# Norms, routing and scatter of a mixture of experts in chunks of four tiles, and expert weights copied by three engines

### What does this kernel compute?

```python
def _L0_attn_ref(resid_pre, ...):
    ...
    attn_out = jnp.einsum('bqhk,hkd->bqd', z, W_O) + b_O
    resid_mid = resid_pre + attn_out
    return resid_mid + _layernorm(resid_mid, ln2_w, ln2_b)

def _L0_ffn_ref(x, Wr, br, W1, b1, W2, b2):      # 2048 tokens of 128, 16 experts of 256
    xt = x.reshape(-1, d)
    probs = jax.nn.softmax(xt @ Wr + br, axis=-1)
    w, idx = jax.lax.top_k(probs, 2)
    w = w / jnp.clip(jnp.sum(w, axis=-1, keepdims=True), 1e-09)
    comb = jnp.zeros((T, E)).at[jnp.arange(T)[:, None], idx].add(w)
    h = jax.nn.gelu(jnp.einsum('td,edh->teh', xt, W1) + b1, approximate=False)
    o = jnp.einsum('teh,eho->teo', h, W2) + b2
    return (xt + jnp.einsum('teo,te->to', o, comb)).reshape(*token_shape, d)

# whole program, x of shape (8, 256, 128)
x = _layernorm(x + _L0_attn_ref(x, ...))
x = _layernorm(x + _L0_ffn_ref(x, ...))
x = _layernorm(x + _L1_attn_ref(x, ...))
x = _layernorm(x + _L1_ffn_ref(x, ...))
```

### What does the change do?

Norms, router logits, choice of experts, positions and scatter now go chunk by chunk on all engines. The position in an expert's rows is accumulated by small matmuls over the chunks so far, and the choice is made on the logits ahead of the softmax, which moves behind it. In the expert loop POOL copies W1 and b1 of each tile, and ACT (odd tiles) and DVE (even tiles) copy W2 and b2; b2 is added as DVE takes the result out of PSUM. Each engine loads an expert's or row's register inside the loop, just before its use. The transposed combination weights and the matmuls of b2 fall away.

```diff
+            sp_.dma_start(w2all[:, :, KE, :], A["L0_ffn_b2"].rearrange("e d -> (e d)").partition_broadcast(P)
+                          .rearrange("p (e d) -> p e d", e=NE)).then_inc(d_w, 16)
 
             sp_.wait_ge(d_route, MAPPED)
-            rows_of = [sp_.value_load(tile_row[0:1, j:j + 1]) for j in range(TILES)]
             sp_.wait_ge(d_sent, 2 * NT * 16)
 
             def fetch(j):
+                row = sp_.value_load(tile_row[0:1, j:j + 1])
                 if j >= XB:
                     sp_.wait_ge(d_tr, j - XB + 1)
-                sp_.dma_start(xtile[j % XB], xd[bass.ds(rows_of[j], P), :]).then_inc(x_tile[j % XB], 16)
...
-            for q in range(NC + 1):
-                if q < NC:
-                    pool.wait_ge(c_mid, q + 1)
-                    pool.tensor_tensor(uC[q % 2], mid[q % 2], x0[:, q * CH:(q + 1) * CH, :], ALU.add).then_inc(c_u, 1)
-                    pool.wait_ge(c_var, c_count(q, 0))
-                    ln_rstd(q, 0)
-                if q >= 1:
-                    pool.wait_ge(c_var, c_count(q - 1, 1))
-                    ln_rstd(q - 1, 1)
-
-            pool.wait_ge(d_route, PLACED)
+            def residual(c):
+                pool.wait_ge(c_mid, c + 1)
+                pool.tensor_tensor(uC[c % 2], mid[c % 2], x0[:, c * CH:(c + 1) * CH, :], ALU.add).then_inc(c_u, 1)
+
+            def mid_rstd(c):
+                pool.wait_ge(c_var, 2 * c + 1)
+                ln_rstd(c, 0)
+
+            def post_rstd(c):
+                pool.wait_ge(c_var, 2 * c + 2)
+                ln_rstd(c, 1)
+
+            def send(c, t0, n):
+                pool.wait_ge(d_route, placed(c))
+                for t in range(c * CH + t0, c * CH + t0 + n):
+                    for k in range(2):
+                        pool.indirect_dma_start(out=xd, out_offset=bass.IndirectOffsetOnAxis(ap=sloti[:, k, t:t + 1], axis=0),
+                                                in_=acc[:, t, :], in_offset=None).then_inc(d_sent, 16)
+
+            residual(0)
+            mid_rstd(0)
+            post_rstd(0)
+            residual(1)
+            mid_rstd(1)
+            post_rstd(1)
             pool.wait_ge(d_fill, SLOTS * 16)
-            for t in range(NT):
-                for k in range(2):
-                    pool.indirect_dma_start(out=xd, out_offset=bass.IndirectOffsetOnAxis(ap=sloti[:, k, t:t + 1], axis=0),
-                                            in_=acc[:, t, :], in_offset=None).then_inc(d_sent, 16)
+            send(0, 0, 2)
+            residual(2)
+            mid_rstd(2)
+            send(0, 2, 2)
+            post_rstd(2)
+            send(1, 0, 2)
+            residual(3)
+            mid_rstd(3)
+            send(1, 2, 2)
+            post_rstd(3)
+            send(2, 0, CH)
+            send(3, 0, CH)
+
+            def first_weights(j):
+                expert = pool.value_load(tile_ei[0:1, j:j + 1])
+                if j >= 3:
+                    pool.wait_ge(d_g, j - 2)
+                pool.tensor_copy(w1s[j % 3], w1all[:, bass.ds(expert, 1), :].rearrange("p a n -> p (a n)")
+                                 ).then_inc(d_w1s, 1)
+
+            pool.wait_ge(d_route, MAPPED)
+            pool.wait_ge(d_b1, 1)
+            pool.wait_ge(d_w, 4 * 16)
+            for j in range(TILES):
+                first_weights(j)
...
+            turned_out_x1(0)
+            doubled(0)
+            turned_out_x1(1)
+            doubled(1)
+            turned_out_x1(2)
             act.wait_ge(c_o, NC)
             act.activation(w1all[:, :, HE:WROW], vec[:, R_B1:R_B1 + NE * KE].rearrange("p (e k) -> p e k", k=KE),
                            ACT.Copy).then_inc(d_b1, 1)
-            for c in range(NC):
-                act.wait_ge(c_xtps, c + 1)
-                act.activation(xT[:, c * CH * P:(c + 1) * CH * P], bank(4 + c % 2), ACT.Copy).then_inc(c_xt, 1)
+            doubled(2)
+            turned_out_x1(3)
+            doubled(3)
...
+            def second_weights(j):
+                expert = act.value_load(tile_ei[0:1, j:j + 1])
+                if j >= 4:
+                    act.wait_ge(d_out, j - 3)
+                act.activation(w2s[j % 4], w2all[:, bass.ds(expert, 1), :, :].rearrange("p a k n -> p (a k n)"), ACT.Copy)
...
+            act.wait_ge(d_w, 4 * 16)
             for j in range(TILES):
+                if not of_dve(j):
+                    second_weights(j)
                 gelu(j)
...
-                turn_x1(c)
-                if c:
-                    logits(c - 1)
-            logits(NC - 1)
...
+            def rank(c):
+
+                blocks = CH + (c == NC - 1)
+                ranks = bank(c % 2)[:, 0:blocks * NE].rearrange("p (t e) -> p t e", e=NE)
+                if c < 2:
+                    pe.wait_ge(vec_ready, VEC_TURNED)
+                else:
+                    pe.wait_ge(d_route, placed(c - 2))
+                pe.matmul(ranks, ones[:], ebase_share[:].unsqueeze(1).to_broadcast([P, blocks, NE]), start=True, stop=False,
+                          skip_group_check=True)
+                for t in range(c * CH):
+                    pe.matmul(ranks, ones[:], sel[:, t, :].unsqueeze(1).to_broadcast([P, blocks, NE]), start=False, stop=False,
+                              skip_group_check=True)
+                pe.wait_ge(d_route, selected(c))
                 for t in range(CH):
+                    if t + 1 < blocks:
+                        pe.matmul(ranks[:, t + 1:blocks, :], ones[:],
+                                  sel[:, c * CH + t, :].unsqueeze(1).to_broadcast([P, blocks - t - 1, NE]), start=False,
+                                  stop=False, skip_group_check=True)
+                pe.matmul(ranks[:, 0:CH, :], lower[:], chunk(sel, c), start=False, stop=True,
+                          skip_group_check=True).then_inc(d_rank, 1)
+
+            attn_out0(2, 0, 1)
+            turn_x1(0)
+            logits(0)
+            attn_out0(2, 1, 1)
+            rank(0)
+            attn_out0(2, 2, 2)
+            turn_x1(1)
+            logits(1)
+            attn_out0(3, 0, 1)
+            rank(1)
+            attn_out0(3, 1, 3)
+            turn_x1(2)
+            logits(2)
+            rank(2)
+            turn_x1(3)
+            logits(3)
+            rank(3)
+            pe.wait_ge(d_tiles, 1)
+            for k in range(2):
+                mm = pe.matmul(bank(2)[0:1, k * P:k * P + TILES], tile_col[:, k:k + 1], ident[:, 0:TILES],
+                               start=True, stop=True)
+            mm.then_inc(d_rank, 1)
 
...
             def up(j):
+                pe.wait_ge(d_w1s, j + 1)
                 pe.wait_ge(d_xT, j + 1)
...
-                                   w2all[:, bass.ds(experts[j], 1), kt, :], start=(kt == 0), stop=(kt == KE - 1))
+                                   w2s[j % 4][:, kt * D:(kt + 1) * D], start=(kt == 0), stop=(kt == KE - 1))
...
+            def select(c):
+                dve.wait_ge(c_lg, c + 1)
+                dve.tensor_tensor(chunk(lg, c), bank(2 + c % 2)[:, 0:CH * NE].rearrange("p (t e) -> p t e", t=CH),
+                                  br[:].unsqueeze(1).to_broadcast([P, CH, NE]), ALU.add)
+                dve.drain()
+                for t in range(c * CH, (c + 1) * CH):
+                    dve.max(m8[:, t, :], lg[:, t, :])
+                dve.drain()
+                dve.tensor_copy(chunk(top2, c)[:, :, 0:2], chunk(m8, c)[:, :, 0:2])
+                dve.drain()
+                for t in range(c * CH, (c + 1) * CH):
+                    dve.match_replace(rest[:, t, :], top2[:, t, :], lg[:, t, :], ABSENT)
+                dve.drain()
+                dve.tensor_tensor(chunk(sel, c), chunk(rest, c), chunk(lg, c), ALU.not_equal)
+                dve.drain().then_inc(d_route, 1)
...
+            def place(c):
+                dve.wait_ge(d_rank, c + 1)
+                dve.tensor_tensor(chunk(pos, c), bank(c % 2)[:, 0:CH * NE].rearrange("p (t e) -> p t e", t=CH), chunk(sel, c),
+                                  ALU.mult)
+                dve.drain()
+                first, second = chunk(slotf[:, 0, :], c), chunk(slotf[:, 1, :], c)
+                dve.tensor_reduce(first, chunk(pos, c), AX.X, ALU.max)
+                dve.tensor_reduce(second, chunk(pos, c), AX.X, ALU.add)
+                dve.drain()
+                dve.tensor_copy(chunk(sloti[:, 0, :], c), first)
+                dve.tensor_tensor(second, second, first, ALU.subtract)
+                dve.drain()
+                dve.tensor_copy(chunk(sloti[:, 1, :], c), second)
+                dve.drain().then_inc(d_route, 1)
+
             mid_stats(0)
-            for c in range(NC):
-                if c + 1 < NC:
-                    mid_stats(c + 1)
-                if c >= 1:
-                    post_apply(c - 1)
-                post_stats(c)
-            post_apply(NC - 1)
-
-            bc = lambda v: v.unsqueeze(2).to_broadcast([P, NT, NE])
+            post_stats(0)
+            post_apply(0)
+            mid_stats(1)
```

(183 more changed lines are left out.)

110 lines of the change are left out of this document (24 added, 86 removed).

### What did one profiled run look like?

The page is one execution under the profiler, slowest core; times in us unless marked ns, Lnnn a source line. Parts: engine busy times, 40 slices in busy tenths (PEclk is TensorE's granted clock), DMA queues, the critical chain, the costliest instruction groups (busy, mean ns, idle before and its releaser), DMA issues.

```text
span 1036.4 us, 21996 instructions
## 1 busy us (share of the span) xinstructions
PE 819.2 (79%) x6366; PEld 600.3 (58%) x6366; DVE 660.8 (64%) x1968; ACT 586.9 (57%) x1793; POOL 511.1 (49%) x567
## 2 busy tenths in 40 slices
PE   3599999999998422894546357999989999998883
PEld 2477777777778412794345124666656676666662
DVE  5277777777756670463454246877767877887654
ACT  2287888788740100352233126878868788886650
POOL 4154444444433247003652267777757777776511
PEclk9999999999999655898567569999989999999997
DMA  7534344444400501332100000000000000000001
GB/s 151 178 144 154 144 152 147 149 149 147 152 9 2 162 26 51 89 109 67 34 23 8 11 0 1 2 2 1 2 31 10 10 20 0 0 2 1 11 2 30
DMA packets 62189, 61.86 MB, mean 60 GB/s; under 512 B 13996, under 2 KB 50351, under 8 KB 62127
## 3 DMA queue, kind: packets, MB, share of 16 engines
q1 hardware_dynamic: 60078, 56.91, 16.8%
q0 software_dynamic: 2048, 4.20, 1.4%
HBM read 16.51 MB, written 23.00 MB: 38 GB/s over the span
## 4 chain that ended last, share of the span: by engine, by line
PE 58%; DVE 10%; POOL 9%; issue 8%; ACT 8%; SPq 3%; DVEq 2%; DMA 1%; PEld 1%; POOLq 1%; PEldq 0%; ACTq 0%
PE psum L1314 6%; PE psum L1060 5%; PE psum L1083 5%; PE psum L1093 5%; PE psum L1104 5%; PE psum L1073 4%; ACT scratch L962 3%; PE psum L1328 3%; PE psum L1372 3%; POOL big L677 3%; POOL routed_in L668 3%; PE psum L1434 3%; PE psum L1224 3%; PE psum L1394 2%; PE psum L1215 2%
## 5 line engine op out<-in xcount | busy, mean ns | idle before, releaser
L623 POOL TENSOR_TENSOR scratch<-scratch 128x256 f32<-128x256 f32 (+1 forms) x128 | 105.7, 826 | 151.9 <-DVE scratch L1542 147.3
L962 ACT ACTIVATE scratch<-psum,scratch 128x128 f32<-128x128 f32 x256 | 113.8, 458 | 44.8 <-DVE scratch L1885 43.0
L826 ACT ACTIVATE scratch<-psum,scratch 128x256 f32<-128x256 f32 x256 | 117.7, 472 | 8.2 <-DVE scratch L1560 8.0
L728 POOL TENSOR_TENSOR big<-big 128x512 f32<-128x512 f32 x64 | 81.8, 1277 | 77.2 <-DVE big L1866 77.2
L737 POOL TENSOR_TENSOR scratch<-scratch,mhalf 128x16 f32<-128x16 f32 x32 | 93.0, 2905 | 18.0 <-DVE scratch L1872 18.0
L1314 PE MATMUL psum<-wqkv,scratch 128*128 128x512 f32 x128 | 73.9, 661 | 19.9 <-DVE big L1866 15.0
L1857 DVE TENSOR_REDUCE scratch<-big 128x8 f32<-128x512 f32 x64 | 43.8, 684 | 61.1 <-ACT big L936 60.9
L1060 PE MATMUL psum<-scratch 128*128 128x256 f32 x256 | 67.9, 389 | 9.3 <-DMA scratch<-xT 8.2
L677 POOL DMA_INDIRECT big<-routed_out,backi x32 | 31.2, 976 | 74.9 <-DMA routed_out<-scratch 66.3
L816 ACT ACTIVATE scratch<-psum,scratch 128x256 f32<-128x256 f32 x64 | 30.3, 473 | 64.6 <-PE psum L1060 64.4
L936 ACT ACTIVATE big<-psum 128x512 f32<-128x512 f32 x64 | 38.5, 601 | 47.0 <-PE psum L1314 47.0
(11 more groups left out here) (275 smaller groups left out, 2225.1 us busy)
## 6 DMA issues: line engine op xcount, KB each, us to landing
routed_in<-zfill SPq DMA_DIRECT2D x64, 256.0 KB, 2.2
scratch<-w_qkv SPq DMA_DIRECT2D x64, 193.0 KB, 2.1
scratch<-xT SPq DMA_DIRECT2D x64, 128.0 KB, 2.1
scratch<-routed_in SPq DMA_DIRECT2D x47, 64.0 KB, 1.8
routed_out<-scratch SPq DMA_DIRECT2D x47, 64.0 KB, 1.6
big<-in_L_ffn_W SPq DMA_DIRECT2D x1, 2048.0 KB, 8.2
wqkv<-in_L_ffn_wqkv SPq DMA_DIRECT2D x2, 512.0 KB
out<-stream SPq DMA_DIRECT2D x4, 256.0 KB, 2.3
```

Source lines behind the costliest of these rows:

```text
L623: pool.tensor_tensor(y, y, rs[s][:, t, :].unsqueeze(2).to_broadcast([P, 2, n]), ALU.mult).then_inc(b_p, 1)
L728: pool.tensor_tensor(qk[s][t][:, j * INNER:(j + 1) * INNER], t1[i % 2], t2[i % 2], ALU.add).then_inc(f_add, 1)
L826: last = act.activation(pr[s][:, t, h, :], scores_of(s)[:, h, t * S:(t + 1) * S], ACT.Exp, bias=nb[s][:, 2 * t + h:2 * t + h + 1], accum_o ...
L962: last = act.activation(p1[k][:, h, t, :], bank(h)[:, t * P:(t + 1) * P], ACT.Exp, bias=nb1[k][:, h, t:t + 1], scale=rq8[s][:, t, 2 * a + ...
```

### How long did it take before?

| quantity | value |
|---|---|
| median of 3 executions | 1038.69 us (1038.59 to 1041.56) |
| profiled execution, its own time | 1038.18 us |
| its span in the trace | 1036.4 us |
| PE busy | 819.2 us (79%) |
| DVE busy | 660.8 us (64%) |
| ACT busy | 586.9 us (57%) |
| POOL busy | 511.1 us (49%) |

### What was predicted before the run?

It took a serial chain of norms, routing and POOL's scatters between the attentions, and PE in the expert loop, as the bounds: 1038.7 - 23 (overlap) + 4 (loop waits), about 1020 us, range 1008 to 1033.

### What happened to the run time?

Change in run time: -2.3%.

The kernel took 1013.45 us (median of 10 runs, 1009.42 to 1017.43) against 1038.64 us before: a ratio of 0.9773, 95% interval 0.9748 to 0.9798, or 25 us less. The profiled execution took 1016.33 us with a span of 1014.6 us, 21.8 us less than the span before.

What follows compares the result with a forecast made beforehand.

Steps and rivals of the forecast that it cites:

- The overlap: Between the two attentions: scattering starts after the first of four chunks; first expert tile at 396 us instead of 419, 23 gained.
- Its first step: Between the attentions: about 20 us from the first norm chunk to that chunk's positions.
- VectorE's remaining small operations: Map, return positions and weights, which the scatters used to hide, end a few microseconds after the scatters.
- The loss in the expert loop: Expert loop: POOL 1.0 and ACT about 1.1 us a tile, just under PE's 1.22; waits cost 0.1 a tile, 4 in all.
- The price of a register load: Expert loop: about 0.35 us per load on DVE, as 47 fill the 16.44 us ahead of its first weight copy.
- The slower way: Expert loop: register load with copy takes POOL 1.8 us a tile, 28 us more, about 1044 us; chance of slower 0.07.

### Why was the prediction right, and where its steps were not?

**The main cause.** The time fell because the scatters, 32 indirect DMAs at 1.26 us each on GpSimd, run beside the norms and the routing of the later chunks instead of behind all of them. With every other part of the change kept and only the scatters held back until the last chunk was placed, the kernel took 1041.7 us against 1013.45: 28 us, more than the whole gain of 25. From the first norm chunk to the first expert tile it was 98.3 us before, 75.0 us after, and 100.9 us in that run. The gain is not the overlap's alone, as an earlier start of the norms, told below, adds to it: without that start the same kernel took 1027.8 us, only 10 to 11 us less than before.

**The overlap was sized right by luck, as two errors cancel.** The prediction put 75 us between the first norm chunk and the first expert tile (396 less 320.8), and 75.0 was measured. Its first step, 20 us to the first chunk's positions, measured 19.4. But it let GpSimd be busy almost without a break and end 67 us after the start; it ended at 71, since it stood idle 4.2 us for the positions of the last chunk. Against that, the prediction held that VectorE's remaining small operations would end a few microseconds after the scatters; they ended at 382 us, ahead of the first fetched tile at 384.3, and cost nothing. The 4.2 us came from TensorE: VectorE waited 5.77 us for the matmuls that accumulate the last chunk's positions, which ran from 360.9 to 368.8 us at a granted clock of 0.50. Most of them use only the choices of the earlier chunks, but stand behind the last chunk's logits; issuing them earlier was not tried.

**A step was missing: the earlier start.** The prediction took the start of the first norm chunk, 320.8 us, as fixed. The change also lets TensorE report the end of the first attention before it projects the first eight tiles, and the chunk started at 309.4. Some 1.6 us of that lie in the attention ahead, whose last transpose came at 300.84 us instead of 302.46; the rest is this part. With that part alone undone the chunk started at 318.7, the last scatter left 10.9 us later, and the kernel took 1027.8 us. Alone on the kernel before it is worth only 4 us (1034.8), as VectorE then waits for the projection. So the forecast gain was 19 us where 25 came. That it missed by only 6 us is in part luck: against these 11.4 us, which it left out, stand a loss in the expert loop that was 3.8 us larger than forecast and 4.4 us at the end of the kernel, which nothing in it foresaw.

**The loss in the expert loop was half sized and wrongly explained.** The prediction allowed 4 us, 0.1 us a tile, because GpSimd and ScalarE would lie just under TensorE's 1.22 us a tile. First tile to first gather grew by 7.8 us. Of this, 5.05 us are 40 steady tiles, 0.126 us each: the size per tile was near. The cause was another. GpSimd's copy took 0.40 us instead of the 0.65 estimated, which was scaled from an addition with two inputs, and GpSimd idled 34 of 55 us. VectorE, on every even tile, loaded a register and copied weights (0.47 us and 0.42 us) ahead of taking the next turned tile out of PSUM. SyncE's queue, which issued a put, a register load and a fetch in 1.28 us a tile, lay just behind. Moving VectorE's load ahead of an idle wait left the time unchanged (1016.1 us) and a tile at 1.32 us; so did moving SyncE's loads alone ahead of the loop (1015.7 us, one run). Both together gave 1.12 us a tile, where SyncE's loads lay ahead of the loop, and 1008.0 us.

The other 2.7 us fell on the first six tiles, for which the prediction had no term. ScalarE loaded its gelu table with the first tiles already multiplied, and TensorE's first down matmul waited 1.01 us for the gelu:

```profile
386.61 1.28 ACT L943 ACT_TABLE_LOAD   x1 [15.48 <-PE psum L1302]
...
388.58 1.22 PE L1311 MATMUL psum<-scratch 128*128 128x128 f32 x4 [1.01 <-ACT scratch L943]
```

Before, that load stood 27 us ahead of the first tile:

```profile
391.86 1.28 ACT L873 ACT_TABLE_LOAD   x1
```

From the third turn to the fourth it took 3.30 us instead of 2.35, and so in every profile: 3.30 or 3.31 with this loop, 2.35 with the loop before. That is 0.95 of the 2.7 us. The rest went with the granted clock, 0.52 over these six tiles against 0.68. The table load alone does not account for that clock: with both engines' register loads moved and the table load in the same place it was 0.62, and in the kernel before with only the early report, where the table load lay far ahead, 0.61. What set it stays open. The Trainium skill's page "ScalarE: Activation LUTs", in the section "What ACT_TABLE_LOAD costs", gives about 1283 ns for the load itself; this trace agrees with 1.28 us.

**The price of a register load was taken right and charged to the wrong engines.** The prediction put it at 0.35 us, from 47 loads back to back in 16.44 us. In the loop 0.47 us stood between VectorE's output and its copy, and 0.13 us with the load moved away: 0.34 us for the load, as estimated. On SyncE the 0.48 us between a put and a fetch fell to 0.19: 0.29 us. But the prediction counted the loads on GpSimd and ScalarE, which had time, and left out VectorE and SyncE, where they lay on the path.

**The slower way did not come.** It needed 1.8 us a tile on GpSimd. Its three first copies took 1.36 us together.

**What stays open.** The last stretch, 452.0 us long before, took 456.4 after, with no code of it changed. The end of it in the window view, before, after, and with both VectorE's and SyncE's register loads moved (columns: window, its length, busy us and instructions of TensorE's matmuls, its weight loads, VectorE, ScalarE and GpSimd, granted clock, DMA share, GB/s):

```profile
944.40:1036.40 92.00, 65.65 (x578) 49.12 (x576) 49.17 (x149) 45.35 (x132) 28.75 (x25) 0.89 0.04 13
```

```profile
918.20:1014.60 96.40, 69.90 (x598) 51.20 (x590) 50.66 (x153) 45.93 (x133) 30.05 (x27) 0.85 0.04 12
```

```profile
911.50:1003.80 92.30, 65.12 (x584) 48.75 (x583) 50.43 (x153) 45.80 (x133) 29.20 (x26) 0.91 0.04 13
```

These windows begin 360 us behind the first QKV matmul of the last layers. There the changed kernel still had 598 matmul instructions to come and the kernel before 578: it was already about 1.8 us behind (VectorE's 651st operation of the stretch came 352.2 us after that matmul instead of 350.4). The other 2.6 us were lost in the windows, at a granted clock of 0.85 against 0.89. The third kernel has the change too, and its whole last stretch took 452.3 us, so the change does not force the loss. But in the four other profiles with the changed expert loop the stretch took 456.1 to 458.3 us, and in the kernel before with only the early report 452.4. Why the clock was granted less there was not tried.

### What carries over to other kernels?

Where a long run of issues on one engine stands behind a long calculation on others, cut both into chunks and start issuing after the first; here that hid 26 of 40 us of issues (75.0 us from the first norm chunk to the first expert tile, 100.9 with the scatters held back). It is worth looking what starts the chain, as a barrier moved ahead of unrelated work adds its whole length once the chain can use it. In a software pipeline across engines, count the register loads and the copies that an engine does in program order ahead of the one operation that another engine waits for, and put the loads where the engine idles anyway. Name every queue's time per tile, the DMA-issuing one too: here the path through VectorE stood at 1.32 us, SyncE at 1.28 and the loop with both lifted at 1.12, and lifting one limit alone showed nothing.

### What did the runs show of the hardware that was not expected?

A register load in front of a DMA issue is dear for the issuing queue: with the loads taken ahead of the loop SyncE's put and fetch took 0.99 us instead of 1.28, so the load cost 0.29 us beside 0.33 and 0.42 us for the two issues themselves. A page of the Trainium skill, "Perfetto Trace Analysis", says in "DMA Optimizations" that it may make sense to give the inputs and the outputs of a loop to different DMA-capable engines; no run here tried it. GpSimd issued its scatters mostly every 1.26 us while VectorE worked, as it did while VectorE idled. And the releaser that a profile prints can be a bystander: GpSimd's copy stood on TensorE's weight loads with 11.6 us, and moving a register load of VectorE took that wait away (0.4 us left).
